# Layer 1's gathered groups at fixed tiles of a chunk, and layer 2's pairs of node blocks every three slots with their sends in twos

## The chip, the cores and the metric

One core of a Trainium2 chip runs the kernel. The metric is the device time of one execution in microseconds (us). The engines are TensorE (PE; its weight loads are listed apart as PEld), VectorE (DVE), ScalarE (ACT), GpSimd (POOL) and SyncE (SP), which issues most plain transfers. Engines run their own instruction streams and wait for each other through semaphores.

## What is computed

A graph of 6250 nodes with 256 features and 206,250 directed edges (sorted by destination) passes two convolution layers and a projection; then a layer with eight experts, of which each node takes two, is applied to the result.

```python
deg_out = jax.ops.segment_sum(edge_weight, src, num_segments=N_NODES)
deg_in = jax.ops.segment_sum(edge_weight, dst, num_segments=N_NODES)
norm = edge_weight * jax.lax.rsqrt(deg_out[src] * deg_in[dst] + EPS)
def _gcn_layer(x, W, b, src, dst, norm, n_nodes):
    xt = x @ W
    msg = xt[src] * norm[:, None]
    agg = jax.ops.segment_sum(msg, dst, num_segments=n_nodes)
    return jax.nn.relu(agg + b)
h6 = _gcn_layer(h5_all, W6, b6, src, dst, norm, N_NODES)
h7 = _gcn_layer(h6, W7, b7, src, dst, norm, N_NODES)
out = h7 @ Wp + bp
```

The expert layer normalizes each row, takes the best two of eight by a router, and adds their two-layer networks, weighted.

## The kernel before

Nodes are handled in blocks of 128, two blocks to a pair (25 pairs). The edges are split in two kinds. The first ones are worked off densely: 720 tiles of 128 edges, 30 tiles to a chunk, 24 chunks, and a chunk becomes a dense matrix (adjacency of 128 destinations by all nodes) that TensorE multiplies with the node table. The others are gathered: 112 groups a layer, each of eight indirect transfers of 128 rows of the node table.

*Layer 1's loop* (about 468 to 2000 us) runs over 60 tiles, two chunks, an iteration. Per tile t, VectorE adds the tile's matrix into the chunk (add_tile, L1112) and makes the one-hot matrices of tile t + 3 (L1092 to L1094), ScalarE scales them (tile_parts, L1460), and TensorE builds the matrix of tile t + 2 with three matmuls (build_tile, L1714). VectorE's add waits for TensorE's build, and TensorE's next build waits for VectorE's add, since two banks take turns. Beside it TensorE applies the chunk before, two matmuls a tile (apply_step, L1722) in tiles 3 to 28 of a chunk; tiles 29, 0, 1 and 2 have none.

A group passes these steps: GpSimd gathers its rows into one of four ring places (gathers, L805), as soon as the sums of the group four before are done; TensorE sums them by destination window (sums, L1736) and ScalarE copies the sums (copy_sums, L1443); TensorE combines them with the rows that the group before left (combine, L1746 and L1748), ScalarE copies these (copy_rows, L1449) and waits first for the store of the group before; SyncE stores them (store_group, L602). VectorE makes a group's matrices ahead (next_matrix, L1122 to L1128). In the loop a table puts the sums of eight groups at tiles 2, 9, 16, ... 51 of each 60:

```python
GROUP_AT = [7 * s + 2 for s in range(GPI)]
COMBINE_AFTER = 3
```

The copies come one tile behind the sums, the combine three, the next group's matrices in the sums' own tile. A group is in the loop 96 times; 16 more follow in a tail (2000 to 2217 us), where pairs of node blocks are turned into layer 2's table.

*Layer 2* (2217 to about 3830 us) is written as slots: four to a chunk, which is only loaded and applied here, and one group in each of the first 112 slots, in the order sums, three apply steps, the first part of a pair's stage, combine, the other apply steps, the last part of the stage. A pair of node blocks takes four stages in four slots (PAIR_SLOTS) once its rows are complete: rows read back, transposed, projected, routed and placed. A list of starts, made ahead from the groups that each pair needs, puts one pair behind the other, so that a slot holds one stage of one pair at most: 121 slots. GpSimd issues the gathers of slot n and behind them, SEND_LAG slots after a pair's start, one of four scatters that send its rows to their experts (send, L813). A send waits until the pair is placed, in stage 3, and until the send before it has landed:

```python
wait_apart(pool, placed, i + 1)
wait_apart(pool, sent, (i * (2 * PT) + q) * 16)
```

Setup and degrees stand ahead of this (to 457 us), the experts behind it (3850 to 4370 us).

## Time and profile before

| what | us |
|---|---|
| median of 3 runs | 4379.2 (4374.1 to 4387.15) |
| profiled execution | 4371.96, its span 4370.1 |
| layer 1's loop | 468 to 2000 |
| layer 1's tail | 2000 to 2217 |
| layer 2 | 2217 to about 3830 |
| experts | 3850 to 4370 |

The span is what the profiler saw from the first instruction to the last; the execution's own time is slightly longer. Busy shares are sums over an engine's instructions; "remote" as a releaser is a semaphore update to which the trace shows no instruction that ends then, "issue" a wait for nothing that it shows.

### The profile page before, as it was taken

Reading aid. Unit: us, or ns where it says so; the run is one execution under the profiler, and the core shown is the slowest. Engines: PE = TensorE matmul, PEld = TensorE weight load, DVE = VectorE, ACT = ScalarE, POOL = GpSimd, SP = SyncE. Lnnn points to the kernel's source line nnn. Section 1 sums busy time; section 2 is a strip of 40 time slices with the busy share of each in tenths; the row PEclk is TensorE's granted clock in tenths of the full one; section 3 lists DMA queues with packets and bytes.
Section 4 is the critical chain, followed back from the end, with each engine's and each line's share of the span. In section 5 each row is a group of like instructions: output and inputs, shape, how many; then the busy total and the mean of one; then the engine's idle time right before and its main releaser. Section 6 shows DMA issues by size and latency. Waiting matters only on the chain.

```text
span 4370.1 us, 58587 instructions
## 1 busy us (share of the span) xinstructions
PE 3149.3 (72%) x17257; PEld 2075.8 (48%) x17257; DVE 1989.2 (46%) x7494; ACT 1386.9 (32%) x3705; POOL 1984.1 (45%) x2006
## 2 busy tenths in 40 slices
PE   4674387787777777776657887878777854478885
PEld 3463144444444444444434555555555532267775
DVE  7999555555555555552200233333323323433332
ACT  5675344444444444441310110011001101044453
POOL 0000544454444444445446666666666656123332
PEclk9988699999999999998878889888889865589998
DMA  2002344434434443445635555555555454133334
GB/s 88 8 24 75 84 135 133 137 110 136 134 101 136 137 137 105 135 136 185 159 92 161 180 189 172 171 174 166 153 172 184 128 179 108 43 61 59 57 59 99
DMA packets 208607, 535.63 MB, mean 123 GB/s; under 512 B 42925, under 2 KB 138437, under 8 KB 202053
## 3 DMA queue, kind: packets, MB, share of 16 engines
q0 software_dynamic: 105936, 263.26, 24.2%
q1 hardware_dynamic: 99796, 253.82, 16.8%
q10 hardware_dynamic: 2592, 15.16, 0.9%
q8 instruction: 131, 2.15, 0.2%
q14 instruction: 152, 1.24, 0.1%
HBM read 380.42 MB, written 158.05 MB: 123 GB/s over the span
## 4 chain that ended last, share of the span: by engine, by line
PE 36%; another core or an unknown queue 19%; DVE 15%; issue 12%; DMA 9%; ACT 5%; DVEq 2%; SPq 1%; ACTq 0%; POOLq 0%; POOL 0%
PE bank L1722 13%; DMA acc<-arena 6%; PE bank L1714 6%; PE bank L1736 3%; PE bank L1748 3%; PE bank L1746 3%; DVE arena L942 3%; DVE arena L1112 3%; DMA zrow<-zsum 2%; PE bank L1768 2%; PE bank L1863 2%; ACT arena L1460 2%; PE bank L1873 1%; ACT arena L1452 1%
## 5 line engine op out<-in xcount | busy, mean ns | idle before, releaser
L805 POOL DMA_INDIRECT arena<-table,src_i x1792 | 1712.6, 956 | 1433.0 <-PE bank L1736 674.8
L1722 PE MATMUL bank<-arena 128*128 128x257 f32 x4704 | 1291.7, 412 | 57.4 <-issue 42.2
L1722 PEld LDWEIGHTS bank<-arena 128*128 128x128 f32 x4704 | 923.4, 206 | 312.8 <-issue 171.7
L1714 PE MATMUL bank<-arena 128*128 128x343 bf16 x2160 | 471.7, 332 | 418.8 <-DVE arena L1112 227.8
L1112 DVE TENSOR_TENSOR arena<-arena,bank 128x343 f32 x720 | 366.0, 508 | 673.8 <-remote 273.8
L1460 ACT ACTIVATE arena<-arena 128x128 bf16<-128x128 bf16 x1440 | 486.6, 393 | 450.4 <-DVE arena L1094 344.8
L1714 PEld LDWEIGHTS bank<-arena 128*128 128x128 bf16 x2160 | 181.2, 101 | 709.4 <-DVE arena L1112 379.0
L1443 ACT COPY zs<-bank 128x257 f32<-128x257 f32 x224 | 82.7, 369 | 869.1 <-remote 689.4
L1736 PE MATMUL bank<-arena,s_all 128*32 128x257 f32 x3584 | 304.0, 442 | 46.0 <-issue 44.4
L852 POOL DMA_INDIRECT acc<-arena x105 | 168.4, 1604 | 345.1 <-ACT arena L1567 251.4
L1122 DVE TENSOR_TENSOR arena<-iota_f,rel 128x256 bf16<-128x256 f32 x224 | 94.3, 421 | 414.4 <-PE bank L1748 212.2
L1863 PE MATMUL bank<-arena 128*128 128x128 f32 x1680 | 220.8, 286 | 63.0 <-DVE arena L1277 62.8
L1686 PE MATMUL bank<-arena 128*128 128x150 bf16 x1616 | 184.6, 273 | 111.9 <-DVE arena L942 105.5
L1746 PE MATMUL bank<-zs,arena 128*64 128x257 f32 x448 | 168.8, 463 | 112.2 <-ACT zs L1443 90.3
L1449 ACT COPY zc<-bank 64x257 f32<-64x257 f32 x224 | 82.4, 368 | 525.8 <-PE bank L1748 333.4
L1863 PEld LDWEIGHTS bank<-arena 128*128 128x128 f32 x1680 | 203.3, 198 | 81.4 <-DVE arena L1277 81.0
L1094 DVE TENSOR_SCALAR arena<-iota_b,arena 128x128 bf16<-128x128 bf16 x720 | 234.7, 326 | 0.0
L1092 DVE TENSOR_SCALAR arena<-iota_key,arena 128x343 bf16<-128x343 bf16 x720 | 223.6, 311 | 0.0
L1686 PEld LDWEIGHTS bank<-arena 128*128 128x128 bf16 x1616 | 141.3, 115 | 157.6 <-DVE arena L942 153.5
L1452 ACT COPY arena<-zero 128x2160 f32<-128x2160 f32 (+1 forms) x96 | 149.4, 1563 | 180.5 <-remote 124.5
L1873 PE MATMUL bank<-arena 128*128 128x256 f32 x840 | 202.2, 385 | 0.0
L796 POOL PARTITION_ALL_REDUCE bad_all<-bad_f x1 | 0.4, 382 | 441.0 <-DVE bad_f L1084 441.0
(216 smaller groups left out, 3451.8 us busy)
## 6 DMA issues: line engine op xcount, KB each, us to landing
chunks<-arena SPq DMA_DIRECT2D x24, 3307.5 KB
arena<-chunks SPq DMA_DIRECT2D x22, 3307.5 KB
arena<-table,src_i POOLq DMA_INDIRECT x1792
zsum<-zc SPq DMA_DIRECT2D x224, 64.2 KB
arena<-sorted_x SPq DMA_DIRECT2D x105, 132.5 KB
zrow<-zsum SPq DMA_DIRECT2D x50, 257.0 KB
arena<-in_W ACTq DMA_DIRECT2D x16, 512.0 KB
arena<-chunks ACTq DMA_DIRECT2D x2, 3307.5 KB
```

What stands on the lines that cost most here:

```text
L805: pool.indirect_dma_start(gat[:, r, j, :], None, table[L], bass.IndirectOffsetOnAxis(ap=src_i[:, col:col + 1], axis=0)).then_inc(gathered[ ...
L1092: dve.tensor_scalar(ohk[:, r], iota_key[:, 0:KEYS], key[:, t:t + 1], None, ALU.is_equal)
L1094: dve.tensor_scalar(parts[:, r, 0], iota_b[:, :], lo_f[:, t:t + 1], w3f[:, 0, t:t + 1], ALU.is_equal, ALU.mult).then_inc(onehot_made, 1)
L1112: dve.tensor_tensor(win, win, ps_b[t % 2].rearrange("p (h w) -> p h w", w=TW), ALU.add).then_inc(added, 1)
L1460: last = act.activation(parts[:, r, i], ohl[:, r], ACT.Copy, scale=w3f[:, i, t:t + 1])
L1686: last = pe.matmul(ps_do, oh_lo[:, r, j // TI, :, j % TI], whi[:, r, j // TI, :, :, j % TI].rearrange("p i n -> p (i n)"), start=False, st ...
L1714: last = pe.matmul(ps_b[t % 2], parts[:, t % OH_RING, i], ohk[:, t % OH_RING], start=(i == 0), stop=(i == 2))
L1722: last = pe.matmul(ps_ap, adj[:, c % 2, h, 0:P], xp[:, h], start=(h == 0), stop=(h == XB_ALL - 1))
L1736: last = pe.matmul(ps_seg[q * WIN:(q + 1) * WIN, :], s_mat[:, r, q * TQ + j], gat[:, r, q * TQ + j], start=(j == 0), stop=(j == TQ - 1))
L1746: last = pe.matmul(ps_z, cm[:, m % 2, 0:GROWS], zs[:, :], start=True, stop=(n == 0))
L1863: last = pe.matmul(ps_h[j % 2][:, c], w1_e[:, j % 2, k, c * P:(c + 1) * P], xeT[:, j % 2, k], start=(k == 0), stop=(k == KD - 1))
L1873: last = pe.matmul(ps_y[j % 2], hs[:, j % 2, c], w2_e[:, j % 2, c], start=(c == 0), stop=(c == HC - 1))
```

## The change

In layer 1 three tables by chunk of 30 tiles replace the even spacing: sums at tiles 0, 1, 13 and 16, the combine at 1, 2, 15 and 18, the matrices of the group two ahead at 6, 9, 20 and 24. Within a tile, combine comes ahead of sums, and ScalarE copies in the order chunk, rows, sums. In layer 2 pairs start three slots apart where their groups allow it, so that the last stage of one pair shares a slot with the first of the next, the older first: 118 slots. The sends come five and six slots behind the start, two at a time, and only the first of a pair waits for the sends before it (all four do for the last pair).

```diff
-GROUP_AT = [7 * s + 2 for s in range(GPI)]
-COMBINE_AFTER = 3
+SUMS_AT, COMBINE_AT, MATRIX_AT = (0, 1, 13, 16), (1, 2, 15, 18), (6, 9, 20, 24)
-PAIR_SLOTS = 4
+PAIR_SLOTS, PAIR_EVERY = 4, 3
-SEND_LAG = 7
+SEND_LAG = 5
...
+        def groups_at(places, t):
+
+            c, u = divmod(t, CT)
+            return [4 * c + places.index(u)] if u in places else []
...
-                slot += PAIR_SLOTS
+                slot += PAIR_EVERY
             return starts
...
-        STAGE_AT = {slot + s: (i, b, s) for i, (slot, b) in enumerate(STARTS) for s in range(PAIR_SLOTS)}
+        STAGES_AT = [[(i, b, n - slot) for i, (slot, b) in enumerate(STARTS) if 0 <= n - slot < PAIR_SLOTS]
+                     for n in range(SLOTS)]
+
+
+        SENDS_AT = [[(i, n - slot - SEND_LAG) for i, (slot, b) in enumerate(STARTS) if n - slot - SEND_LAG in (0, 1)]
+                    for n in range(SLOTS + SEND_LAG)]
...
             def send(i, slot, q):
 
                 wait_apart(pool, placed, i + 1)
-                wait_apart(pool, sent, (i * (2 * PT) + q) * 16)
+
+                if q == 0 or not isinstance(i, int) or i == NPAIR - 1:
+                    wait_apart(pool, sent, (i * (2 * PT) + q) * 16)
...
-                    turn = STAGE_AT.get(n - SEND_LAG)
-                    if turn:
-                        i, _, q = turn
-                        send(i, i % 2, q)
+                    for i, half in SENDS_AT[n]:
+                        for q in range(half * PT, half * PT + PT):
+                            send(i, i % 2, q)
...
                 next_matrix(0, 0)
+                next_matrix(0, 1)
...
-                        if u in GROUP_AT:
-                            n = it * GPI + GROUP_AT.index(u) + 1
-                            next_matrix(0, n)
+                        for n in groups_at(MATRIX_AT, t):
+                            next_matrix(0, n + 2)
...
-                        if u - 1 in GROUP_AT:
-                            copy_sums(0, it * GPI + GROUP_AT.index(u - 1))
-                        if u - COMBINE_AFTER in GROUP_AT:
-                            n = it * GPI + GROUP_AT.index(u - COMBINE_AFTER)
-                            copy_rows(0, n)
                         if c >= 0:
                             chunk_copies(c, step)
+                        for n in groups_at(COMBINE_AT, it * 2 * CT + u):
+                            copy_rows(0, n)
+                        for n in groups_at(SUMS_AT, it * 2 * CT + u):
+                            copy_sums(0, n)
...
-                if stage:
-                    stage_last(stage[0], stage[2])
+                for i, _, s in stages[:1]:
+                    stage_last(i, s)
+                for i, _, s in stages[1:]:
+                    stage_first(i, i % 2, s)
+                    stage_last(i, s)
...
-                        if u in GROUP_AT:
-                            n = it * GPI + GROUP_AT.index(u)
+                        for n in groups_at(COMBINE_AT, t):
+                            combine(0, n)
+                        for n in groups_at(SUMS_AT, t):
                             sums(0, n)
-                        if u - COMBINE_AFTER in GROUP_AT:
-                            n = it * GPI + GROUP_AT.index(u - COMBINE_AFTER)
-                            combine(0, n)
```

*Place 1: TensorE at a chunk's beginning in layer 1's loop.* L1714 is a tile's build, L1722 and L1724 an apply step, L1736 a group's sums, L1746 and L1748 its combine. Before, from the last tile of a chunk to its combine in tile 5:

```order
L1714 MATMUL bank4<-arena 128x343 x3
L1714 MATMUL bank3<-arena 128x343 x3
L1714 MATMUL bank4<-arena 128x343 x3
L1714 MATMUL bank3<-arena 128x343 x3
L1736 MATMUL bank0<-arena,s_all 32x257 x8
L1714 MATMUL bank4<-arena 128x343 x3
L1722 MATMUL bank2<-arena 128x257
L1724 MATMUL bank2<-zcd,cseld 1x257
L1714 MATMUL bank3<-arena 128x343 x3
...
L1746 MATMUL bank1<-zs,arena 64x257
L1748 MATMUL bank1<-zc,arena 64x257
```

After, the same place (each line number is 11 higher):

```order
L1725 MATMUL bank4<-arena 128x343 x3
L1725 MATMUL bank3<-arena 128x343 x3
L1747 MATMUL bank0<-arena,s_all 32x257 x8
L1725 MATMUL bank4<-arena 128x343 x3
L1757 MATMUL bank1<-zs,arena 64x257
L1759 MATMUL bank1<-zc,arena 64x257
L1747 MATMUL bank0<-arena,s_all 32x257 x8
L1725 MATMUL bank3<-arena 128x343 x3
L1757 MATMUL bank1<-zs,arena 64x257
L1759 MATMUL bank1<-zc,arena 64x257
L1725 MATMUL bank4<-arena 128x343 x3
```

Before, one group's sums stand in tile 2; after, two groups' sums and combines stand in tiles 0 to 2, in which no apply step stands, with one build between the two sums.

*Place 2: GpSimd in layer 2, about the first pair that is sent.* L805 are gathers, eight to a group (the first waits for its ring place), L813 is a send. Before:

```order
L805 DMA arena<-table,src_i 128x257 [waits seg_done]
L805 DMA arena<-table,src_i 128x257 x7
L813 DMA sorted_x<-arena 51584x265 [waits iota_made,sent,placed]
L805 DMA arena<-table,src_i 128x257 [waits seg_done]
L805 DMA arena<-table,src_i 128x257 x7
L813 DMA sorted_x<-arena 51584x265 [waits iota_made,sent,placed]
```

After (L816 are the gathers, L826 the sends):

```order
L816 DMA arena<-table,src_i 128x257 [waits seg_done]
L816 DMA arena<-table,src_i 128x257 x7
L826 DMA sorted_x<-arena 51584x265 [waits iota_made,sent,placed]
L826 DMA sorted_x<-arena 51584x265 [waits placed,iota_made]
L816 DMA arena<-table,src_i 128x257 [waits seg_done]
L816 DMA arena<-table,src_i 128x257 x7
L826 DMA sorted_x<-arena 51584x265 [waits placed,iota_made] x2
```

Before, each send stands alone between two groups' gathers; after, two sends stand together, one group's gathers follow, then the other two sends, and the groups behind follow each other without a send until the next pair's turn.

## Rows read from the trace of the kernel before

**Rows 1.** The page: span and section 1, busy us, share of the span, instructions
```profile
span 4370.1 us, 58587 instructions
PE 3149.3 (72%) x17257; PEld 2075.8 (48%) x17257; DVE 1989.2 (46%) x7494; ACT 1386.9 (32%) x3705; POOL 1984.1 (45%) x2006
```

**Rows 2.** Busy time by stretch: us; PE, PEld, DVE, ACT, POOL (instructions); clock, DMA, GB/s
```profile
468.00:2000.00 1532.00, 1176.53 (x6374) 678.73 (x6372) 869.15 (x3254) 669.92 (x1737) 753.84 (x790) 0.92 0.41 126
2500.00:3400.00 900.00, 720.03 (x3543) 475.91 (x3543) 283.19 (x1302) 89.22 (x241) 571.20 (x593) 0.87 0.56 173
```

**Rows 3.** The waits, 600 to 1900 us: total us, times, longest
```profile
POOL arena L805 <- PE bank L1736: 495.5, 81, 12.0
DVE arena L1112 <- remote: 221.5, 64, 4.8
```

**Rows 4.** Order of time, layer 1, 955 to 972 us: start, length, engine, line, idle before
```profile
956.27 0.94 POOL L805 DMA_INDIRECT arena<-table,src_i  x1 [7.25 <-PE bank L1736]
...
958.03 0.51 DVE L1112 TENSOR_TENSOR arena<-arena,bank 128x343 f32 x1 [0.19 <-PE bank L1714]
...
958.52 0.60 PE L1714 MATMUL bank<-arena 128*128 128x343 bf16 x3
...
959.34 0.51 DVE L1112 TENSOR_TENSOR arena<-arena,bank 128x343 f32 x1 [0.19 <-PE bank L1714]
...
965.06 0.94 POOL L805 DMA_INDIRECT arena<-table,src_i  x1 [0.30 <-issue]
...
967.96 0.51 DVE L1112 TENSOR_TENSOR arena<-arena,bank 128x343 f32 x1 [4.44 <-remote]
...
969.89 0.50 DVE L1112 TENSOR_TENSOR arena<-arena,bank 128x343 f32 x1
...
970.92 0.50 DVE L1112 TENSOR_TENSOR arena<-arena,bank 128x343 f32 x1
```

**Rows 5.** Busy time by stretch, a burst of gathers in layer 2
```profile
2287.50:2294.50 7.00, 6.79 (x40) 4.62 (x41) 0.98 (x4) 0.52 (x2) 5.46 (x6) 1.00 0.41 95
2294.50:2306.30 11.80, 8.09 (x38) 4.34 (x37) 0.18 (x1) 0.63 (x2) 8.76 (x10) 0.95 0.38 105
2306.30:2310.00 3.70, 0.79 (x2) 0.00 (x0) 0.80 (x4) 0.11 (x1) 1.05 (x1) 0.50 0.38 89
```

**Rows 6.** Order of time, the beginning of layer 1's loop
```profile
473.11 0.51 DVE L1112 TENSOR_TENSOR arena<-arena,bank 128x343 f32 x1 [1.28 <-PE bank L1714]
...
480.81 0.51 DVE L1112 TENSOR_TENSOR arena<-arena,bank 128x343 f32 x1 [6.46 <-issue]
...
494.25 0.95 POOL L805 DMA_INDIRECT arena<-table,src_i  x1 [0.30 <-issue]
...
500.52 0.51 DVE L1112 TENSOR_TENSOR arena<-arena,bank 128x343 f32 x1 [18.57 <-remote]
```

**Rows 7.** Order of time in layer 2: GpSimd and the sums of TensorE
```profile
2856.05 1.05 POOL L805 DMA_INDIRECT arena<-table,src_i  x1 [3.37 <-PE bank L1736]
...
2866.24 1.05 POOL L813 DMA_INDIRECT sorted_x<-arena  x1 [0.30 <-issue]
2869.27 0.97 POOL L805 DMA_INDIRECT arena<-table,src_i  x1 [1.97 <-remote]
...
2882.58 0.97 POOL L805 DMA_INDIRECT arena<-table,src_i  x1 [2.17 <-remote]
...
2906.41 1.08 PE L1736 MATMUL bank<-arena,s_all 128*32 128x257 f32 x16
```

**Rows 8.** The waits, 2600 to 3400 us
```profile
POOL arena L805 <- remote: 91.5, 42, 3.6
...
POOL arena L805 <- PE bank L1736: 49.3, 11, 7.3
```

**Rows 9.** Order of time on GpSimd, 3690 to 3840 us, sends after the last gathers
```profile
3754.85 0.97 POOL L813 DMA_INDIRECT sorted_x<-arena  x1 [23.40 <-DVE arena L1224]
...
3820.67 0.97 POOL L813 DMA_INDIRECT sorted_x<-arena  x1 [22.28 <-DVE arena L1224]
```

More of the change, by code:

```diff
@@ L547, in layer2_slots @@
                 c, j = n // 4, n % 4
-                f(n, c if c < CHUNKS else None, j, n if n < L1_GROUPS else None, STAGE_AT.get(n))
+                f(n, c if c < CHUNKS else None, j, n if n < L1_GROUPS else None, STAGES_AT[n])
         def blocks_of(b):
@@ L703, in _, with layer2_slot @@
                 store_table(NPAIR - 1)
-                def layer2_slot(n, c, j, g, stage):
-                    if stage and stage[2] == 0:
-                        i, b, _ = stage
+                def layer2_slot(n, c, j, g, stages):
+                    for i, b, s in stages:
+                        if s:
+                            continue
                         if b in DENSE_PAIRS:
@@ L724, in layer2_slot @@
                         store_rows(1, CHUNKS - 1)
-                    if stage and stage[2] == PAIR_SLOTS - 1:
-                        store_acc(stage[0], stage[1])
+                    for i, b, s in stages:
+                        if s == PAIR_SLOTS - 1:
+                            store_acc(i, b)
                 layer2_slots(layer2_slot)
@@ L1239, in pair_stage, with layer2_slot @@
                     first_output(i)
-            def layer2_slot(n, c, j, g, stage):
+            def layer2_slot(n, c, j, g, stages):
                 if n + 1 < L1_GROUPS:
@@ L1245, in layer2_slot @@
                     merge_rows(1)
-                if stage:
-                    i, b, s = stage
+                for i, b, s in stages:
                     pair_stage(i, b, s, i % 2, i // 2, i - 1 if i > 1 else None)
@@ L1386, in _ @@
                     n = LOOP_GROUPS + k + 1
-                    if n < L1_GROUPS:
+                    if k and n < L1_GROUPS:
                         next_matrix(0, n)
@@ L1528, in stage_of, with layer2_slot @@
                     weights_T(i)
-            def layer2_slot(n, c, j, g, stage):
+            def layer2_slot(n, c, j, g, stages):
                 if j == 0 and 0 < n <= 4 * (CHUNKS - 1):
@@ L1536, in layer2_slot @@
                     copy_sums(1, g)
-                if stage:
-                    stage_of(stage[0], stage[2])
+                for i, _, s in stages:
+                    stage_of(i, s)
                 if g is not None:
                     copy_rows(1, g)
-                if stage and stage[2] == 2:
-                    half_tanh(stage[0])
+                for i, _, s in stages:
+                    if s == 2:
+                        half_tanh(i)
             def block_T(j):
@@ L1621, in _ @@
                             tile_parts(it * 2 * CT + u + OH_RING)
-                        if u - 1 in GROUP_AT:
-                            copy_sums(0, it * GPI + GROUP_AT.index(u - 1))
-                        if u - COMBINE_AFTER in GROUP_AT:
-                            n = it * GPI + GROUP_AT.index(u - COMBINE_AFTER)
-                            copy_rows(0, n)
                         if c >= 0:
                             chunk_copies(c, step)
+                        for n in groups_at(COMBINE_AT, it * 2 * CT + u):
+                            copy_rows(0, n)
+                        for n in groups_at(SUMS_AT, it * 2 * CT + u):
+                            copy_sums(0, n)
                 for k in range(TAIL):
@@ L1829, in stage_last, with layer2_slot @@
                     second_bias(i)
-            def layer2_slot(n, c, j, g, stage):
+            def layer2_slot(n, c, j, g, stages):
                 steps = range(SLOT_STEPS[j], SLOT_STEPS[j + 1]) if c is not None else range(0)
@@ L1838, in layer2_slot @@
                     apply_step(1, c, step)
-                if stage:
-                    stage_first(stage[0], stage[0] % 2, stage[2])
+                for i, _, s in stages[:1]:
+                    stage_first(i, i % 2, s)
                 if g is not None:
@@ L1844, in layer2_slot @@
                     apply_step(1, c, step)
-                if stage:
-                    stage_last(stage[0], stage[2])
+                for i, _, s in stages[:1]:
+                    stage_last(i, s)
+                for i, _, s in stages[1:]:
+                    stage_first(i, i % 2, s)
+                    stage_last(i, s)
             def block_T(j):
@@ L1907, in _ @@
                             apply_step(0, c, step)
-                        if u in GROUP_AT:
-                            n = it * GPI + GROUP_AT.index(u)
+                        for n in groups_at(COMBINE_AT, t):
+                            combine(0, n)
+                        for n in groups_at(SUMS_AT, t):
                             sums(0, n)
-                        if u - COMBINE_AFTER in GROUP_AT:
-                            n = it * GPI + GROUP_AT.index(u - COMBINE_AFTER)
-                            combine(0, n)
                 pe.wait_ge(added, DT)
```

## The prediction

> **What bounds the kernel now.** I read the page first, then the stretches, then the waits, then single stretches in order of time. The page shows TensorE busy for 72% of the span and no engine near full [rows 1], so the loss has to be looked for stage by stage. In layer 1's loop (468 to 2000 us) TensorE is busy 1176.5 of 1532 us, and in the middle of layer 2 720.0 of 900 us [rows 2]: 23% and 20% of the time is idle, and GpSimd, which issues the gathers, is busy only 49% and 63%. Is TensorE starved of gathered rows? No. In layer 1 it is GpSimd that waits for TensorE's sums, 495.5 us over 81 groups [rows 3]. In layer 2 the eight gathers of one group begin at 2856.05 and the sums that use them start at 2906.41, 50 us later [rows 7]. Gathers are early nearly everywhere, so relief of GpSimd is not by itself worth time.
>
> The idle time of layer 1 has another form. VectorE's add of a tile waits 221.5 us in 64 of the 81 groups for a release that the trace doesn't name ("remote") [rows 3], 2.7 us per group of that window (600 to 1900 us). The order of time shows where: a burst of eight gathers is issued from 956.27 to 966.0; up to there tiles with an apply step follow each other at 1.31 us (958.03 to 959.34); then the next add starts only at 967.96, after 4.44 us idle, two microseconds behind the last issue; afterwards two adds stand 1.03 us apart (969.89, 970.92) [rows 4]. TensorE's result for the tile was late while gathers were being issued, and came when the burst was over. Two longer bursts show the same, larger. Sixteen gathers without a pause from 2287.5 on, the last of them just behind 2306.3 (POOL's counts): TensorE is busy 6.79 of the first 7 us, 8.09 of the next 11.8 and 0.79 of the last 3.7 [rows 5], so 0.2 + 3.7 + 2.9 = 6.8 us are lost. The 31 gathers that end at 495.2: three adds stand at 473.11, 480.81 and 500.52 [rows 6], 27.4 us for two tiles that take 2.6 when nothing is late, so 24.8 us are lost. So: the first seven or eight microseconds of a burst cost nothing, the rest stops TensorE's results wholly or in part, until 2 to 5 us behind the last issue. What a burst costs grows faster than its length: 2.7 us for 8 gathers on the mean, 6.8 for 16, 24.8 for 31.
>
> **The change in layer 1.** Four groups a chunk remain, with the same instructions; their places move from one every seven tiles to tiles 0, 1, 13 and 16 of 30. GpSimd may refill a ring place as soon as that group's sums are done, so the refills of two groups, 10 us each (8 at 1.25 us, by 956.27 to 965.06 in [rows 4]), now run end to end: the second sums are done one tile (1.3 us) or three tiles (4 us) behind the first, before the first refill ends. The loop has 48 such pairs.
>
> - A pair of groups before: two bursts of 8 at 2.7 us, 5.5 us. After: one burst of 16. Lower bound, TensorE's own idle time in the 16-burst of layer 2, 6.8 us [rows 5]: +1.3. Upper bound: in layer 1 each tile goes from TensorE to VectorE and back, so late results stop the loop itself, as in [rows 6]; of 16 gathers that is 19.7 us of issue and 2 behind it, less the free 8.7 (956.27 to 965) and one tile, 12 us: +6.5. I take +3, in the lower half since [rows 5] is the one burst of just this length: 48 x 3 = **+144** (62 to 312).
> - The tiles 29, 0, 1 and 2 have no apply step, and TensorE has room there: a tile is 1.31 us with one and 1.03 without, and its three builds fill 0.60 of that [rows 4]. At most 0.43 x 4 x 24 = 41 us of group work can hide there; I take half, **-20**.
> - ScalarE's second row copy, one tile behind the first, must wait until the first group's store has landed. I have no row for that wait in this order; below it is nothing (ScalarE is busy 669.9 of 1532 us [rows 2]), above 2 us a chunk, 48. I take 0.
> - The 32 gathers at the loop's beginning become 48, since groups 0 and 1 free their places at once: 0 to 20 us (16 x 1.25), I take **+10**.
> - Earlier one-hot matrices, the zeroing ahead of the copies, and one more matrix ahead are the same instructions on engines with idle time: nothing. If VectorE's idle time were gone, an earlier matrix could push an add back by its own length, but it is busy 869.2 of 1532 us [rows 2].
>
> Layer 1: +134.
>
> **The change in layer 2.** Before, GpSimd alternates eight gathers and one send, and behind every send it stands still for 2 us (2866.24 to 2869.27 for one send [rows 7]; 91.5 us in 42 places of 800 us [rows 8]). That pause cuts the bursts to eight. GpSimd waits for sums only 49.3 us there [rows 8]; a slot lasts 13.3 us by its cadence, four slots 53 us. TensorE is idle 20% of this, 10.6 us.
>
> After, a pair's sends come five and six slots behind its start, two each. GpSimd runs three to four slots ahead of TensorE (50 us by [rows 7]), and what it sends is made in the pair's fourth slot. So at slot start + 5 it must wait: the sums of slot start + 1 released its gathers, and the send needs the end of slot start + 3, two slots or 25 us later. It then lags, and issues what it owes with few stops: four groups and four sends need 40 us and 5 (1.25 each, if the pause is gone) to 12 us (3.0 each, as now), 45 to 52 us, against the 53 us that TensorE takes. The bursts grow from 8 to between 16 and 32 gathers. By [rows 5] two bursts of 16 lose 13.6 us, by [rows 6] one of 31 loses 24.8, against the 10.6 of now, which hold other waits too: +3 to +14 per four slots, or nothing if the sends' pause still cuts the bursts. I take +5 for some 21 of the 25 pairs: **+105** (0 to 300). That q = 1 to 3 no longer wait for the send before them is worth nothing where GpSimd is not waited for.
>
> At the end no groups are left and a pair's four slots are a chain of their own: the sends of the last three pairs begin between 3754.85 and 3820.67, 33 us for four slots [rows 9]. After, 118 slots in place of 121, since consecutive pairs share a slot: three slots of 8.2 us, **-24** (20 to 33). The last pair's four sends stay apart.
>
> **Sum.** The profiled execution took 4371.96 us (span 4370.1), 7 us under the median of 4379.2. 4372 + 134 + 105 - 24 = 4587, about 4590.
>
> **Rivals.**
> - *Faster: a gather costs the same in a short and a long burst.* Then pairs of groups pay 2 x 2.7 as before, layer 2 pays nothing, and 4372 - 30 (room of the four tiles, between 20 and 41) - 24 = 4318. If a burst even pays only once, at its end, 48 x 2.7 less: 4190. For it: bursts of eight differ too (the wait fell in 64 of 81 groups [rows 3], so some cost nothing), and part of the 24.8 us in [rows 6] may belong to the loop's start. Against: 16 gathers lose 6.8 us and TensorE's last microseconds there are nearly empty [rows 5]. It decides if a refill of two groups costs less than 5.5 us. The Trainium skill (SBUF — State Buffer, Who interferes with whom) speaks for this side: transfers have their own way into the memory and never contend with a compute engine. By it late results couldn't come from gathers, and moving them would cost nothing; [rows 4 to 6], where the lateness ends with the burst each time, do not agree.
> - *Only layer 1 loses*, the sends' pauses staying as they are: 4372 + 134 - 24 = 4482. *Only layer 2 loses*: 4372 - 20 + 105 - 24 = 4433.
> - *No change*: the losses come out near 25 to 50 us and the tail and the four tiles pay for them, within 13 us of 4372. That the sends don't come in twos at all can't be: the order on GpSimd fixes it. That their lag of five gives nothing, because the wait is for TensorE's slot either way, is in the sum.
>
> **From this to the numbers.** 0.3% is 13 us, about what three runs of this kernel can tell. Both layers lose: 0.40, 4450 to 4700. One of them alone: 0.24, 4400 to 4500. Faster: 0.28. Near no change: 0.08, of that a part on each side. Slower 0.64, same 0.07, faster 0.29. The likeliest time is 4590. The range from 4300 to 4700 leaves out the far end of the faster case (0.11) and sums near the upper bounds (0.05).
>
> **What would show it.** Gathers in bursts of 16 twice a chunk; VectorE's waits for "remote" fewer, about 48 in the loop, but of 8 to 12 us; the loop's 24 chunks, 63.8 us each now by [rows 2], near 69. In layer 2 one wait of GpSimd of about 25 us at the first sends, longer bursts behind it, and four slots near 58 us. The last sends some 24 us closer behind the last sums. I am wrong if a burst of 16 in layer 1 holds the adds for under 5.5 us, or if bursts in layer 2 stay at eight.

## The result and the profile after

The changed kernel takes 4846.75 us (median of 10 runs, 4823.64 to 4859.89) against 4375.03 of the kernel before (10 runs): 1.107 times as long (95% interval 1.104 to 1.110). The profiled execution took 4849.8 us. In the traces the 478 us more lie in two places, and the end gives a little back:

| stretch, read from the two traces | before | after | difference | predicted |
|---|---|---|---|---|
| layer 1's loop, first add to last add | 1533 | 1811 | +278 | +134 |
| from there to layer 2's first gather | 219 | 221 | +2 | 0 |
| layer 2, first gather to last sums | 1518 | 1734 | +216 | +105 |
| last sums to last send | 94 | 72 | -22 | -24 |
| experts, to the end | 539 | 540 | +1 | 0 |

The page after, span and first line of busy times (as [rows 1]), and the stretches of layer 1's loop and the middle of layer 2 (as [rows 2]; every line number of the engines' work is 11 to 13 higher than before):

```profile
span 4848.0 us, 58515 instructions
...
PE 3283.8 (68%) x17257; PEld 2151.6 (44%) x17257; DVE 1981.1 (41%) x7494; ACT 1383.2 (29%) x3705; POOL 1982.6 (41%) x2006
```

```profile
469.00:2280.00 1811.00, 1263.15 (x6369) 742.42 (x6369) 865.31 (x3255) 665.51 (x1736) 753.43 (x790) 0.83 0.34 106
2800.00:3700.00 900.00, 650.56 (x3022) 412.79 (x3022) 242.54 (x1125) 76.92 (x207) 486.88 (x507) 0.79 0.48 146
```

In layer 1's loop TensorE's 6369 matmuls take 1263 us in place of 1176.5 [rows 2], at a granted clock of 0.83 in place of 0.92: beside the idle time, the same work became longer. The waits of 600 to 1900 us, as [rows 3] (the time waited, how often, the longest):

```profile
POOL arena L816 <- PE bank L1747: 595.3, 35, 21.9
DVE arena L1124 <- remote: 370.0, 74, 9.4
...
ACT zc L1460 <- remote: 148.3, 24, 12.0
PE bank L1725 <- ACT arena L1471: 133.8, 32, 8.9
...
ACT zc L1460 <- PE bank L1759: 69.0, 40, 4.4
```

The last three are ScalarE's row copy, which waits for the combine, and TensorE's build, which waits for ScalarE's scaling. The same waits before:

```profile
ACT zc L1449 <- PE bank L1748: 148.5, 63, 5.8
...
PE bank L1714 <- ACT arena L1460: 34.8, 38, 2.8
```

The add's waits for no named release have grown from 221.5 to 370.0 us in the same window, in which fewer tiles are done. GpSimd's waits for sums are fewer and longer, 35 of 17.0 us on the mean in place of 81 of 6.1, since two groups are often issued behind one wait. One such burst in order of time (start, length, engine, line, idle before), as [rows 4]:

```profile
947.11 0.95 POOL L816 DMA_INDIRECT arena<-table,src_i  x1 [20.19 <-PE bank L1747]
...
952.34 0.51 DVE L1124 TENSOR_TENSOR arena<-arena,bank 128x343 f32 x1 [3.52 <-remote]
...
956.65 0.51 DVE L1124 TENSOR_TENSOR arena<-arena,bank 128x343 f32 x1 [3.12 <-PE bank L1725]
...
957.22 0.61 PE L1725 MATMUL bank<-arena 128*128 128x343 bf16 x3 [0.32 <-DVE arena L1124]
...
964.44 0.51 DVE L1124 TENSOR_TENSOR arena<-arena,bank 128x343 f32 x1 [6.61 <-remote]
...
965.01 1.04 PE L1725 MATMUL bank<-arena 128*128 128x343 bf16 x3 [6.31 <-DVE arena L1124]
...
965.93 1.34 POOL L816 DMA_INDIRECT arena<-table,src_i  x1 [0.30 <-issue]
...
970.09 0.51 DVE L1124 TENSOR_TENSOR arena<-arena,bank 128x343 f32 x1 [3.64 <-remote]
```

Sixteen gathers are issued from 947.11 to 967.3. VectorE's adds stand at 952.34, 956.65, 964.44 and 970.09, where a tile needs 1.0 to 1.3 us. The three matmuls of a build take 0.61 us before the long stop and 1.04 after it. By stretches (columns as in [rows 2]):

```profile
957.00:964.40 7.40, 1.48 (x7) 0.93 (x7) 0.83 (x4) 0.69 (x2) 5.69 (x6) 0.77 1.14 450
964.40:966.40 2.00, 1.39 (x5) 1.03 (x6) 1.96 (x8) 0.69 (x2) 1.41 (x2) 0.50 0.37 132
```

TensorE is busy for 1.48 of the 7.4 us before 964.4, and behind them the granted clock is 0.50, the lower of its two levels (1.2 in place of 2.4 GHz). In the first stretch a finished chunk of 3307.5 KB is stored as well, and the transfer engines' busy share is 1.14 at 450 GB/s; whether that makes the results late is looked at below. Layer 2, GpSimd in order of time, as [rows 7]:

```profile
3244.42 1.00 POOL L826 DMA_INDIRECT sorted_x<-arena  x1 [15.27 <-DVE arena L1236]
3245.73 0.99 POOL L826 DMA_INDIRECT sorted_x<-arena  x1 [0.30 <-issue]
3247.02 0.99 POOL L816 DMA_INDIRECT arena<-table,src_i  x1 [0.30 <-issue]
...
3278.77 0.95 POOL L816 DMA_INDIRECT arena<-table,src_i  x1 [0.30 <-issue]
3284.54 0.94 POOL L816 DMA_INDIRECT arena<-table,src_i  x1 [4.83 <-remote]
...
3309.05 1.00 POOL L826 DMA_INDIRECT sorted_x<-arena  x1 [14.78 <-DVE arena L1236]
```

GpSimd waits 15.3 us for VectorE to have placed the pair, then issues four sends and 24 gathers, 28 transfers, with 0.3 us between them until 3279.7; the next pair's sends wait again at 3309.05, 64.6 us behind the last ones, where four slots took 53. In this stretch TensorE does single matmuls:

```profile
3267.54 1.08 PE L1747 MATMUL bank<-arena,s_all 128*32 128x257 f32 x16
...
3270.05 0.47 PE L1733 MATMUL bank<-arena 128*128 128x257 f32 x1 [1.02 <-issue]
...
3275.70 0.59 PE L1733 MATMUL bank<-arena 128*128 128x257 f32 x1 [1.54 <-issue]
...
3279.89 0.59 PE L1733 MATMUL bank<-arena 128*128 128x257 f32 x1 [1.99 <-issue]
...
3282.70 2.62 PE L1733 MATMUL bank<-arena 128*128 128x257 f32 x4 [0.60 <-issue]
```

Fourteen microseconds pass between the sums' end at 3268.6 and the four matmuls at 3282.7; between them TensorE does eight single matmuls, each 0.8 to 2 us behind the last, waiting for nothing that the profile names, and works normally three microseconds after GpSimd's last issue. Rows that come late are not the cause: from 2900 to 3700 us no sums wait for a transfer, and TensorE's longest idle time before their weight loads and matmuls is 2.0 us. The last two pairs' first sends, as [rows 9]:

```profile
4267.12 0.97 POOL L826 DMA_INDIRECT sorted_x<-arena  x1 [38.40 <-DVE arena L1236]
...
4296.90 0.97 POOL L826 DMA_INDIRECT sorted_x<-arena  x1 [24.98 <-DVE arena L1236]
```

They stand 29.8 us apart in place of 33.

### The profile page after: what moved, and what is told of

Read it like the earlier page. It is cut to its first block, busy times and chain, and to the rows that moved or that the text cites. A ratio compares the mean times of both kernels' runs of the same rounds, so it can differ in the third digit from the quotient of the medians.

```text
span 4848.0 us, 58515 instructions
## 1 busy us (share of the span) xinstructions
PE 3283.8 (68%) x17257; PEld 2151.6 (44%) x17257; DVE 1981.1 (41%) x7494; ACT 1383.2 (29%) x3705; POOL 1982.6 (41%) x2006
## 4 chain that ended last, share of the span: by engine, by line
PE 37%; another core or an unknown queue 22%; DVE 14%; issue 11%; DMA 8%; ACT 5%; DVEq 1%; SPq 1%; POOLq 0%; ACTq 0%; POOL 0%
PE bank L1733 16%; DMA acc<-arena 6%; PE bank L1725 5%; PE bank L1747 3%; PE bank L1757 3%; PE bank L1759 3%; DVE arena L954 2%; DVE arena L1124 2%; PE bank L1779 2%; ACT arena L1471 2%; PE bank L1877 1%; DMA zrow<-zsum 1%; ACT arena L1463 1%; PE bank L1887 1%
## 5 line engine op out<-in xcount | busy, mean ns | idle before, releaser
L816 POOL DMA_INDIRECT arena<-table,src_i x1792 | 1712.7, 956 | 1598.5 <-PE bank L1747 858.1
L1733 PE MATMUL bank<-arena 128*128 128x257 f32 x4704 | 1405.5, 435 | 195.8 <-issue 161.6
L1733 PEld LDWEIGHTS bank<-arena 128*128 128x128 f32 x4704 | 986.4, 219 | 498.1 <-issue 339.4
L1725 PE MATMUL bank<-arena 128*128 128x343 bf16 x2160 | 505.7, 350 | 562.3 <-ACT arena L1471 261.3
L1725 PEld LDWEIGHTS bank<-arena 128*128 128x128 bf16 x2160 | 191.8, 105 | 858.3 <-issue 402.2
L1747 PE MATMUL bank<-arena,s_all 128*32 128x257 f32 x3584 | 283.9, 413 | 57.9 <-issue 57.2
L1757 PE MATMUL bank<-zs,arena 128*64 128x257 f32 x448 | 179.3, 489 | 208.2 <-ACT zs L1454 145.6
L826 POOL DMA_INDIRECT sorted_x<-arena x100 | 99.2, 992 | 444.6 <-DVE arena L1236 401.6
L1877 PEld LDWEIGHTS bank<-arena 128*128 128x128 f32 x1680 | 202.5, 197 | 83.4 <-DVE arena L1288 83.1
L1697 PEld LDWEIGHTS bank<-arena 128*128 128x128 bf16 x1616 | 141.3, 115 | 157.6 <-DVE arena L954 153.5
L1747 PEld LDWEIGHTS bank<-arena,s_all 128*32 128x32 f32 x3584 | 102.9, 115 | 193.2 <-issue 158.2
## 6 DMA issues: line engine op xcount, KB each, us to landing
chunks<-arena SPq DMA_DIRECT2D x24, 3307.5 KB
arena<-chunks SPq DMA_DIRECT2D x22, 3307.5 KB
arena<-chunks ACTq DMA_DIRECT2D x2, 3307.5 KB
```

Of the source, the lines that this page charges most:

```text
L816: pool.indirect_dma_start(gat[:, r, j, :], None, table[L], bass.IndirectOffsetOnAxis(ap=src_i[:, col:col + 1], axis=0)).then_inc(gathered[ ...
L1697: last = pe.matmul(ps_do, oh_lo[:, r, j // TI, :, j % TI], whi[:, r, j // TI, :, :, j % TI].rearrange("p i n -> p (i n)"), start=False, st ...
L1725: last = pe.matmul(ps_b[t % 2], parts[:, t % OH_RING, i], ohk[:, t % OH_RING], start=(i == 0), stop=(i == 2))
L1733: last = pe.matmul(ps_ap, adj[:, c % 2, h, 0:P], xp[:, h], start=(h == 0), stop=(h == XB_ALL - 1))
L1747: last = pe.matmul(ps_seg[q * WIN:(q + 1) * WIN, :], s_mat[:, r, q * TQ + j], gat[:, r, q * TQ + j], start=(j == 0), stop=(j == TQ - 1))
L1757: last = pe.matmul(ps_z, cm[:, m % 2, 0:GROWS], zs[:, :], start=True, stop=(n == 0))
```

## The experiments

Runs with one letter shared a chip and its runs of the kernel before (A 4292, B 4384, C 4292, D 4276, E 4289 us); since chips differ, ratios are compared, and loops only under one letter. "Loop" is layer 1's loop, "layer 2" its stretch from first gather to last sums, both read from the traces. The loop of before on chip A is the 1462 us of the run whose layer 1 is unchanged, on chip C the 1463 us of such a run. Refills are the gathers of a freed ring place. Halves, landing waits and pauses are three ways to stop GpSimd in the middle of a burst or between two groups; each is shown with its run.

| | run | us | ratio to before (95%) | loop | layer 2 |
|---|---|---|---|---|---|
| A | layer 1's change alone | 4660.1 | 1.086 (1.081 to 1.091) | 1841 | 1493 |
| A | layer 2's change alone | 4505.6 | 1.051 (1.047 to 1.055) | 1462 | 1733 |
| A | before, refills in pairs | 4631.6 | 1.079 (1.075 to 1.082) | 1806 | 1508 |
| A | after, refills spread | 4642.1 | 1.082 (1.078 to 1.085) | 1616 | 1725 |
| B | before, halves in layer 1 | 4351.3 | 0.995 (0.991 to 0.999) | 1518 | 1507 |
| B | before, halves in both | 4349.3 | 0.994 (0.991 to 0.996) | 1523 | 1501 |
| B | layer 2's change, lag 7 | 4351.2 | 0.994 (0.992 to 0.996) | 1532 | 1526 |
| B | layer 2's change, single sends, lag 7 | 4354.2 | 0.993 (0.991 to 0.995) | 1544 | 1527 |
| C | after, pauses between groups | 4582.3 | 1.070 (1.066 to 1.074) | 1613 | 1657 |
| C | before, landing waits in layer 1 | 4174.1 | 0.975 (0.971 to 0.978) | 1353 | 1495 |
| C | before, landing waits in both | 4272.7 | 0.997 (0.994 to 1.000) | 1339 | 1617 |
| C | layer 2's change, single sends, lag 5 | 4481.6 | 1.045 (1.041 to 1.049) | 1463 | 1726 |
| D | layer 1's order, even, combine one behind | 4391.0 | 1.026 (1.024 to 1.028) | 1580 | 1493 |
| D | layer 1's order, even, combine three behind | 4244.5 | 0.991 (0.989 to 0.994) | 1453 | 1502 |
| D | layer 1's change with landing waits | 4242.3 | 0.991 (0.988 to 0.993) | 1428 | 1513 |
| D | landing waits, pairs every three, lag 7 | 4142.7 | 0.968 (0.966 to 0.970) | 1335 | 1496 |
| E | after, mended | 4167.6 | 0.971 (0.968 to 0.975) | 1354 | 1520 |

**The two layers apart.** The first two runs take one layer's hunks of the diff each.

> Layer 1's new places alone, layer 2 as before. The changed kernel's trace puts the first add of layer 1 to the last at 1811 us against 1533 before. If the parts are independent (theory): the loop takes 1811 again, 4375 + 278 = about 4650. If one layer's loss came from the other (rival): some other sum, for instance 4500.

> Pairs every three slots and sends in twos with lag five, layer 1 as before. Theory, independent parts: layer 2 from its first gather to its last sums takes 1734 us against 1518, the stretch to the last send 72 against 94, so about 4375 + 216 - 22 = 4570. Rival, a loss only beside the other part: near 4375 - 22.

Each layer loses by itself, where it loses in the whole change: 1841 against 1462 in the loop, 1733 against 1493 in layer 2, and the other layer is unchanged. On chip A the kernel before was faster by 2% than in the first comparison, its loop above all (1462 against 1533), so the losses, 379 us in the loop of layer 1 and 240 in layer 2, add up to more than there.

**Bursts or places.** One run leaves every place as before and only makes GpSimd wait for two groups' sums; the other leaves every place as in the changed kernel and only spreads the refills.

```diff
-                    pool.wait_ge(seg_done, m - RING + 1)
+                    behind = 2 if n % 2 == 0 and m < LOOP_GROUPS else 1
+                    pool.wait_ge(seg_done, m - RING + behind)
```

> The kernel before, with one difference: in layer 1's loop GpSimd waits for the sums of two groups and then issues both refills end to end, 16 gathers in a burst; order and places on all other engines stay. Theory, long bursts make TensorE's results late: most of the 278 us appears, the loop near 1700 to 1850 us, 4540 to 4690 in all. Rival, the new places and order of sums, combines and copies cost the time: gathers are still two groups early, the loop stays at 1533 and the time at 4375.

```diff
                     pool.wait_ge(seg_done, m - RING + 1)
+                    if m < LOOP_GROUPS:
+                        pool.wait_ge(added, CT * ((n - RING) // 4) + (2, 9, 16, 24)[n % 4])
```

> The changed kernel, with one difference: in layer 1's loop each refill waits in addition for the adds of tile 2, 9, 16 or 24 of its chunk, so that GpSimd issues eight gathers at a time, evenly, while sums and combines stay at their new places. Theory, bursts: the loop falls from 1811 back to 1533 or somewhat below it (the four free tiles are used), the whole to 4550 to 4580. Rival, places and order: it stays at 4847.

Bursts alone, with the old places, cost 1806 - 1462 = 344 us, 7.5 us for each of the 46 bursts of sixteen that the trace has. GpSimd's first and last gather of such a burst and VectorE's adds in it, in order of time:

```profile
955.22 1.00 POOL L806 DMA_INDIRECT arena<-table,src_i  x1 [20.79 <-PE bank L1737]
...
961.06 0.51 DVE L1113 TENSOR_TENSOR arena<-arena,bank 128x343 f32 x1 [1.04 <-PE bank L1715]
...
968.22 0.51 DVE L1113 TENSOR_TENSOR arena<-arena,bank 128x343 f32 x1 [6.01 <-issue]
...
974.05 0.95 POOL L806 DMA_INDIRECT arena<-table,src_i  x1 [0.30 <-issue]
978.05 0.51 DVE L1113 TENSOR_TENSOR arena<-arena,bank 128x343 f32 x1 [7.81 <-remote]
```

Three adds stand at 961.06, 968.22 and 978.05: the first six microseconds of the burst are free, then two tiles take 17 us, and the last result comes four microseconds behind the last issue. TensorE and the transfer engines in the same stretch (columns as in [rows 2]):

```profile
961.00:968.20 7.20, 3.49 (x18) 2.23 (x16) 1.16 (x4) 3.35 (x7) 5.37 (x7) 1.00 0.48 110
968.20:978.00 9.80, 4.02 (x23) 1.64 (x23) 2.01 (x8) 0.69 (x2) 5.28 (x6) 0.59 0.35 94
```

Two other causes can be looked for here. The first is the load of the transfer engines. No chunk is stored in this burst, they are busy for 48% and 35% of the time, and the tiles are late all the same. The run's bursts of sixteen say so as a whole: where no chunk is stored beside them (34), their adds stand 14.5 us on the mean further apart than 1.4 us each would give, and where one is (11), 13.9 us. The second is rows that come late, since GpSimd issues them later: from 600 to 1800 us no sums wait for a transfer, and TensorE's longest idle time before them is 1.7 us.

Spreading the refills in the changed kernel, which leaves two bursts of sixteen and otherwise eights or shorter ones, gives 1841 - 1616 = 225 us back. It leaves 154 us that bursts of sixteen do not explain, which the theory had not expected.

**Layer 2: the lag or the twos.** The lag is the number of slots from a pair's start to its first send. All three runs have layer 2's change with layer 1 as before. In the first only the constant of the lag differs, as shown; in the second the four sends stand one a slot, and each waits again for the one before it; the third is the second with lag five.

```diff
-SEND_LAG = 5
+SEND_LAG = 7
```

> Layer 2's change alone, but with the sends in twos at lag seven and eight, where the pair is placed already. If the loss of layer 2 (1733 us from first gather to last sums against about 1490 with the order before on this chip) comes from the wait for the pair's placing at lag five, after which GpSimd issues what it owes in long bursts (theory): the wait of 25 us a pair is gone, layer 2 within 40 us of 1490, whole 4270 to 4330. If it comes from sends in twos without a stop between them, whatever their lag (rival): it stays near 1700, 4480.

> Pairs every three slots, but the sends one a slot at lag seven as before. Theory: the bursts stay at eight, layer 2 as before but for the end, where three slots are saved: 20 to 25 us under before, 4268 to 4275. Rival, two stages in one slot cost more than a slot saved: at or above 4292.

> Pairs every three slots and one send a slot, as in the run with single sends, but with lag five in place of seven, so that the first send of a pair must wait until the pair is placed. Theory, this wait alone makes GpSimd fall behind and then issue in long bursts: layer 2 from 1527 to 1650 to 1740 us, 1.03 to 1.045 of before. Rival, it takes the sends in twos as well: 0.993, as with lag seven.

With lag seven the sends in twos cost nothing (1526 against 1527 us), and what is left of the change is a gain of 0.6%, near what the end gives. Single sends at lag five lose what the change lost in layer 2 (1726 us). GpSimd there, with every row left out that follows the one before by 0.3 us:

```profile
3017.27 0.99 POOL L823 DMA_INDIRECT sorted_x<-arena  x1 [14.94 <-issue]
...
3057.24 0.97 POOL L813 DMA_INDIRECT arena<-table,src_i  x1 [4.89 <-PE bank L1744]
...
3081.57 0.99 POOL L823 DMA_INDIRECT sorted_x<-arena  x1 [14.60 <-issue]
```

Two stops a pair are left, 14.9 us ahead of the first send and 4.9 us in the middle, 64.3 us from pair to pair. In the run with lag seven, over 2500 to 3300 us, the sends wait for next to nothing and the gathers behind have their short waits of before ([rows 8]):

```profile
POOL arena L813 <- remote: 81.8, 37, 3.5
...
POOL sorted_x L823 <- issue: 15.8, 52, 0.3
```

**Shorter bursts.** In the first two runs the second four gathers of a group wait for an add (layer 1) or a combine (layer 2).

```diff
                 for j in range(TG):
+                    if j == TG // 2 and L == 0 and RING <= n < LOOP_GROUPS:
+                        pool.wait_ge(added, 2 * CT * ((n - RING) // GPI) + GROUP_AT[(n - RING) % GPI] + 5)
+                    if j == TG // 2 and L == 1:
+                        pool.wait_ge(z_mm, m - RING + 1)
```

> The kernel before, and in layer 1's loop GpSimd issues four gathers when a ring place is free and the other four only when four more tiles are added: bursts of four or a little longer in place of eight, everything else as before. Theory, only the part of a burst beyond its first seven microseconds costs, and it costs TensorE's results: the waits of the add for no named release shrink, the loop (1462 us on this chip in the last runs) falls by 60 to 200 us, the whole to 4100 to 4230. Rival, each gather costs the same wherever it stands: the loop stays, 4292.

> As the run with halves in layer 1, and in layer 2 the second four gathers of a group wait for the combine of the group four before. Theory: layer 2 gains too, 20 to 150 us, since its 16-bursts and its eights are cut; rival, in layer 2 GpSimd has too little room (gathers and sends fill 80 to 95% of a slot), gathers come late and it loses 20 to 100 us.

These came out inconclusive: the add waited for was there before four gathers were issued, and 91 of the loop's bursts still had eight gathers. The next two wait, in the middle of a group, for the landing of the four gathers just issued, which can't be early (with `L == 0` in the first, as shown, both layers in the second). Behind the second four of a group nothing is added, so bursts of eight remain where the next ring place is free: 38 in the loop, beside 123 of four. The third has such a wait between groups of the changed kernel.

```diff
                 for j in range(TG):
+                    if j == TG // 2 and L == 0:
+                        pool.wait_ge(gathered[r], (m // RING) * (16 * TG) + 16 * j)
```

> The kernel before, and in layer 1 GpSimd waits behind each four gathers until they have landed, some two microseconds (the run with halves set its point too early and still had bursts of eight). Theory: bursts of four cost nothing, the waits of the add for no named release nearly vanish, the loop falls by 60 to 180 us from 1533, the whole to 0.96 to 0.985 of before. Rival, gathers cost the same in any burst: 1.00.

> As landing in layer 1, and the same in layer 2. Theory: a further gain of 20 to 100 us in layer 2, 0.94 to 0.98 of before. Rival, GpSimd has no room for two more microseconds a slot in layer 2 and becomes the bound: layer 2 longer by up to 100 us.

```diff
+                if m:
+                    pool.wait_ge(gathered[(m - 1) % RING], ((m - 1) // RING + 1) * (16 * TG))
```

> The changed kernel, with one difference: ahead of each group's gathers GpSimd waits until the rows of the group before have landed, some two microseconds, so that no burst is longer than eight; all places and sends stay. Theory, TensorE's late results come through as soon as GpSimd stops: the loop of layer 1 falls from 1811 to about 1600 (the new order keeps a loss of its own of some 150, as the run with spread refills had), layer 2 from 1734 to about 1550, the whole from 1.107 times the kernel before to about 1.02 to 1.05 times. Rival, what counts is how many gathers stand in a stretch of time, not that GpSimd stops: it stays at 1.10.

In layer 1 the landing waits take 110 us (7.5%) off the loop of before, though they add nothing but stops of GpSimd, 2.6 us each on the mean (222.6 us in 87 places of 600 to 1800 us):

```profile
903.87 0.95 POOL L807 DMA_INDIRECT arena<-table,src_i  x1 [2.68 <-DMA arena<-table,src_i]
...
907.65 1.00 POOL L807 DMA_INDIRECT arena<-table,src_i  x1 [0.30 <-issue]
...
909.90 0.95 POOL L807 DMA_INDIRECT arena<-table,src_i  x1 [1.25 <-PE bank L1738]
...
913.65 0.95 POOL L807 DMA_INDIRECT arena<-table,src_i  x1 [0.30 <-issue]
...
916.78 0.95 POOL L807 DMA_INDIRECT arena<-table,src_i  x1 [2.18 <-DMA arena<-table,src_i]
```

Each row shown is the first or last of four gathers; here 2.2 and 2.7 us pass while the last one lands. The add's waits for no named release, 137.5 us in 44 places of 600 to 1800 us with the loop of before on another chip and 202.0 in 59 on the first, are down to

```profile
DVE arena L1114 <- remote: 68.8, 28, 4.1
```

In layer 2 the rival came true, 1617 us in place of 1495: GpSimd has no time to spare, and TensorE's sums now wait for their rows (2400 to 3300 us):

```profile
POOL arena L807 <- DMA arena<-table,src_i: 223.9, 58, 12.2
...
PE bank L1738 <- DMA arena<-table,src_i: 199.1, 51, 11.6
```

The changed kernel with pauses between groups gets its loop down to 1613, as expected, layer 2 only to 1657 and not to 1550. The pauses did not cut the bursts there as meant: where two sends stand between two groups, the rows have landed by the time they are issued, and 16 bursts of 18 to 28 transfers remain. What share these have beside the wait for placing was not taken apart.

**What the new order costs.** Sums at tiles 2, 9, 16 and 23 in the order of the change, with the combine one and three tiles behind:

```diff
-SUMS_AT, COMBINE_AT, MATRIX_AT = (0, 1, 13, 16), (1, 2, 15, 18), (6, 9, 20, 24)
+SUMS_AT, COMBINE_AT, MATRIX_AT = (2, 9, 16, 23), (3, 10, 17, 24), (6, 13, 20, 27)
```

> Layer 1 alone with the new order, but its four groups spread over the chunk: sums at tiles 2, 9, 16 and 23, each combine one tile behind (tiles 3, 10, 17, 24), matrices two ahead. The run with spread refills kept bursts of eight and still lost some 150 us of the loop. If that comes from the combine standing one tile behind the sums, where ScalarE's copies wait for TensorE in turn and hold up the tile's own scaling (first guess): the loop stays 80 to 160 us above before's, 1.02 to 1.04. If it comes from two groups standing together at a chunk's beginning (second guess): the loop is as before, 0.99 to 1.005.

```diff
+SUMS_AT, COMBINE_AT, MATRIX_AT = (2, 9, 16, 23), (5, 12, 19, 26), (6, 13, 20, 27)
```

> As the run before, with each combine three tiles behind its sums (5, 12, 19, 26), as in the kernel before, so that what is left of the new order is ScalarE's sequence and the matrices two ahead. First guess: back at before's loop, 0.99 to 1.005. If it stays above 1.02, ScalarE's sequence (chunk, rows, sums, with the sums' copy in the sums' own tile) is the cause.

At these places the distance is the cause: 1580 against 1453 us, both with bursts of eight. ScalarE's sequence and the matrices two ahead together cost nothing (0.991 of the kernel before). The combine ahead of the sums within a tile is not tested by this, since no tile of these runs has both. The add's waits for no named release, with the combine one tile behind and then three, over 600 to 1800 us:

```profile
DVE arena L1115 <- remote: 208.5, 75, 4.5
```

```profile
DVE arena L1115 <- remote: 92.1, 32, 4.0
```

So more results come late, 75 in place of 32. Why the nearer combine does that is open.

> Layer 1's new places alone, with GpSimd waiting behind each four gathers of layer 1 until they have landed. Theory: with bursts of four nothing is late, so the loop falls from 1841 to near the 1353 that the old places gave with these waits, plus what the new order costs by itself, 0 to 150: 0.975 to 1.01 of before. Rival, the new places cost several hundred microseconds by themselves: above 1.04.

The new places, with landing waits, take 1428 us of loop, 0.991 of the kernel before: so most of their loss goes with the shorter bursts. They stay 93 us above the 1335 of the old places with the same waits. How much of this is the order itself is open: the close pairs leave 59 bursts of eight here, and the add still waits 127.0 us in 38 places of 600 to 1800 us for no named release.

**The faster version.** Landing waits in layer 1, pairs every three slots and sends in twos at lag seven, everything else as before; then the same with the order of the change and combines three behind.

> What helped, put together: the kernel before with the landing waits in layer 1, pairs of layer 2 every three slots, sends in twos at lag seven and eight. If the gains add: 0.9745 and 0.994 give 0.968 of before.

> The changed kernel with what the runs pointed at: sums at tiles 2, 9, 16 and 23 and combines three tiles behind, landing waits behind each four gathers of layer 1, sends in twos at lag seven. If the gains of even_three (0.991) and best_of_both (0.968) add: 0.960 of before, the loop of layer 1 near 1310 us. If even_three gained only by missing some late results, which the landing waits remove as well: 0.968.

The first takes 0.968 of the kernel before, as the product of its parts said; the changed kernel takes 1.107 / 0.968 = 1.14 times as long as it. The second, on another chip, takes 0.971 and adds nothing to it. That fits the second of the two expectations, that the order had gained only by fewer late results.

## Why the prediction was wrong

The direction held, and so did the main mechanism, long bursts of gathers that hold back TensorE's results. The time did not: 4847 us lie above the range, whose upper end was 4700, and the loss was 472 us where 215 were forecast. Three terms failed: the burst of a pair in layer 1 and the burst of a pair in layer 2 were sized too small, and the new order was put at nothing, where it costs by itself. On chip A layer 1's change costs 379 us; 225 of them go when the refills are spread, against a term of 144, and 154 stay, against a term of 0.

- *Layer 1, a pair of groups, +3 us.* This term failed. The run with refills in pairs measures it by itself at +7.5, above the upper bound of 6.5. I had put it in the lower half by TensorE's idle time in a burst of layer 2 [rows 5]. But there TensorE has work in hand that waits for no other engine, and in layer 1 each tile goes to VectorE and back, as the upper bound from [rows 6] had it. The term also left out that the clock falls behind a stop (0.50 in the rows above): 87 us of the loop's 278 are longer busy time of the same matmuls, 1176.5 to 1263.2 us. The number of bursts was too high: 33 of the loop's bursts were of sixteen and 30 of eight, not 48 of sixteen.
- *The new order, nothing (at most 48 us).* This failed too: with even places the combine one tile behind costs 127 us of the loop, and with spread refills 154 us remain. I had looked at the store that ScalarE's row copy waits for. In the trace after, from 600 to 1900 us, no wait of the row copy ends with the store; it waits for the combine, 148.3 us with no named release and 69.0 us with it named, where it was 148.5 us before. TensorE's builds wait 133.8 us for ScalarE's scaling behind it, in place of 34.8.
- *The free tiles, -20 us.* No run showed this gain: the new places were above the old ones with landing waits as well, 1428 against 1335.
- *48 gathers at the loop's beginning, +10 us.* They did not come: the burst there is of 32 gathers, as before (the prediction counted 31). The sums that would have released more ended at 472.0 us, but GpSimd's next gather stood until 500.56; their release was late itself.
- *Layer 2, +5 us a pair.* The chain of reasons held at each place: the wait for placing (15 us, 25 forecast), then 24 gathers and four sends in one piece. The size failed: four slots take 64.6 in place of 53 us, +11, inside the bounds of 3 and 14 and far above the value taken; in all +216 in place of +105. The lag of five is the cause, with the sends in twos or singly (1733 and 1726 us, against 1526 and 1527 at lag seven). That the long bursts do it, and not GpSimd's wait as such, is argued from sums that wait for no rows; the one run that shortens the bursts of layer 2 at lag five, the pauses, does it in part and gets to 1657 us.
- *The pause behind a send, 2 us.* It was read as the send's own. In the changed kernel sends and gathers follow each other at 1.3 us (3244.42 to 3247.02), so it isn't; what the gathers behind a send wait for by their order is the sums' result.
- *The end, -24 us.* -22.
- *The rival of the faster side*, a gather costs the same in any burst, and with it the rule of the Trainium skill (SBUF — State Buffer, Who interferes with whom) that transfers never contend with a compute engine: refills in pairs, the same gathers in longer bursts, take 1.079 times as long, so this case disagrees with the rule as far as it is read to cover the results of TensorE. The transfer engines were 38 to 41% busy in the burst of [rows 5], and bursts with and without a chunk's store beside them hold the tiles alike, so their load is not what makes the difference. By what way GpSimd's issuing holds TensorE's results back, no run here shows. The "64 of the 81 groups" for this rival were 64 waits; 57 of the 81 bursts hold one or more.

What the prediction said one would see: the add's waits did not become fewer, 74 from 600 to 1900 us in place of 64, but longer, 5.0 in place of 3.5 us on the mean and 9.4 at most, not 8 to 12; a chunk takes 75.5 us in place of the 69 forecast.

## What to carry to other kernels

Where an engine's results come late, look at what another engine issues in that stretch, and size the loss by a loop of the same dependences, not by one with a queue of free work. A few stops of an engine with time to spare can be worth more than its earliest work, and where it has none they make its work late. A wait in a queue that serves two purposes, as the sends at lag five, delays everything behind it and then releases it in one piece.

## What the runs showed of the hardware

GpSimd's indirect transfers, issued at 1.25 us without a stop, hold back TensorE's results, and in layer 2 the start of its matmuls, from six to eight microseconds after the burst's beginning until two to five microseconds behind its end; in layer 1 two groups issued as sixteen cost 7.5 us more than as twice eight. It does so at 35 to 48% load of the transfer engines too. Stops of 2.6 us on the mean behind the first four gathers of each group take 7.5% off layer 1's loop. The way in which it acts stays open.
